# Sparse expert layer: eight-core Trainium2 kernel, routed rows kept by (choice, token) and slots gathered through an index list

## The edit

- `hs`, its 23 zero stores and the 16 scatters of `ao` go. The rows `ao` are stored plainly to `h_d` in token order as each becomes ready.
- VectorE and 16 small matmuls (92 columns each, in the shared stage ahead of `f` = 2) build two index lists: for each slot row its token (`hid`) and its place (choice, token) in the output (`eid`). An empty slot row has an `eid` beyond the bound and is not stored.
- GpSimd gathers the 23 slots from `h_d` by `hid`, in between its weight loads; SyncE read them plainly from `hs` before. The semaphore groups are no longer fours: slots 12 and 13 are a group, 14 to 19 the next.
- The `ash_d` stores move from SyncE's queue to ScalarE's.
- `eo` has 2048 rows in order (choice, token). GpSimd scatters each slot's rows there (ScalarE stored them plainly before); `g1` and `g2` are plain loads, issued in between the next quarter's stores.
- There is a fourth `x_t` buffer, the shared chunks' ring order is changed, and four more weight casts are ahead of the load of Wo.

```diff
+HG = (0,) * 4 + (1,) * 4 + (2,) * 4 + (3,) * 2 + (4,) * 6 + (5,) * 3
-SG = (4, 7, 3, 5, 1, 0, 2, 6)
+SG = (4, 7, 2, 3, 5, 0, 1, 6)
+XB = (0, 1, 2, 3, 0, 1, 2, 0)
...
-        dram("hs", [NSLOT * P, H], BF16, kind="Internal")
+        dram("h_d", [NTOK, H], BF16, kind="Internal")
-            dram(f"eo{q}", [NSLOT * P, 512], F32, kind="Internal")
+            dram(f"eo{q}", [2 * NTOK, 512], F32, kind="Internal")
...
-        e.wait_ge(self.zero_sem, NSLOT * 16)
-        e.wait_ge(self.pos_ready, 1)
-        for tc in range(8):
-            for j in range(2):
-                e.indirect_dma_start(out=d["hs"][:, :], in_=self.ao[tc][:, :],
-                                     out_offset=bass.IndirectOffsetOnAxis(ap=self.pos[:, j * 8 + tc:j * 8 + tc + 1], axis=0),
-                                     in_offset=None).then_inc(self.scat_sem, 16)
+        def slot_in(s):
+            e.indirect_dma_start(out=self.hTs[s][:, :], in_=d["h_d"][:, :], out_offset=None,
+                                 in_offset=bass.IndirectOffsetOnAxis(ap=self.hid[:, s:s + 1], axis=0)).then_inc(self.hts_sem[HG[s]], 16)
...
+        e.wait_ge(self.hid_ready, 1)
+        e.wait_ge(self.o_done, 32)
         for f in range(8):
+            for s in {0: range(0, 8), 2: range(8, 14), 3: range(17, NSLOT)}.get(f, ()):
+                slot_in(s)
             e.wait_ge(self.sgu_done, f + 1)
             sparse(SG[f])
+        e.wait_ge(self.ash_out, 16)
+        slot_in(16)
+        e.wait_ge(self.ash_dma, 16 * 4)
+        slot_in(14)
+        slot_in(15)
...
+        def eo_store(h):
+            q, s = divmod(h, NSLOT)
+            e.wait_ge(self.eo_evac, h + 1)
+            e.indirect_dma_start(out=d[f"eo{q}"][:, :], in_=self.eo_st[h % 6][:, :],
+                                 out_offset=bass.IndirectOffsetOnAxis(ap=self.eid[:, s:s + 1], axis=0), in_offset=None,
+                                 bounds_check=rows, oob_is_err=False).then_inc(self.eo_sem[h % 6], 16)
+        def pair_in(q, tc):
+            n = 8 * q + tc
+            if tc == 0:
+                for i in range(6):
+                    e.wait_ge(self.eo_sem[i], 16 * (((q + 1) * NSLOT - 1 - i) // 6 + 1))
+            if n >= 4:
+                e.wait_ge(self.mix_done, n - 3)
+            for j, buf in enumerate((self.g1, self.g2)):
+                e.dma_start(out=buf[n % 4][:, :],
+                            in_=d[f"eo{q}"][j * NTOK + tc * P:j * NTOK + (tc + 1) * P, :]).then_inc(self.g_sem[n % 4], 16)
...
-        for q in range(4):
-            if q < 3:
+        e.wait_ge(self.hid_ready, 2)
+        for h in range(4 * NSLOT):
+            q, s = divmod(h, NSLOT)
+            eo_store(h)
+            if s == 21 and q < 3:
                 shared_down(q + 1)
-            for i in range(6):
-                e.wait_ge(self.eo_sem[i], 16 * (((q + 1) * NSLOT - 1 - i) // 6 + 1))
-            for tc in range(8):
...
+            if q >= 1 and 6 <= s < 14:
+                pair_in(q - 1, s - 6)
+            if q >= 1 and 10 <= s < 18:
+                e.wait_ge(self.mix_done, 8 * (q - 1) + s - 9)
+                self.out_store(e, 8 * (q - 1) + s - 10)
+        for tc in range(8):
+            pair_in(3, tc)
...
-        for s in range(NSLOT):
-            e.dma_start(out=d["hs"][s * P:(s + 1) * P, :].rearrange("p (a b) -> p a b", b=256),
-                        in_=self.zero[:, 0:256].unsqueeze(1).to_broadcast([P, 8, 256])).then_inc(self.zero_sem, 16)
+        def h_out(tc):
+            e.wait_ge(self.h_ready, tc + 1)
+            e.dma_start(out=d["h_d"][tc * P:(tc + 1) * P, :], in_=self.ao[tc][:, :]).then_inc(self.hd_sem, 16)
...
-        e.wait_ge(self.scat_sem, 16 * 16)
-        e.wait_ge(self.o_done, 32)
-        for s in range(14):
-            slot_in(s)
-        for s in range(17, NSLOT):
-            slot_in(s)
-        for m in range(4, 8):
-            e.wait_ge(self.ash_out, 2 * (m + 1))
-            e.dma_start(out=d["ash_d"][m - 4], in_=self.a_sh[m][:, :]).then_inc(self.ash_dma, 16)
-        slot_in(16)
-        e.wait_ge(self.ash_dma, 16 * 4)
-        slot_in(14)
-        slot_in(15)
```

More of the change, by code:

```diff
@@ L178, in tensors @@
         self.posf = const("posf", 16, F32)
-        self.pos = const("pos", 16, U32)
         self.dl = const("dl", 8, F32)
@@ L220, in tensors @@
         self.rmsw_row = sb("rmsw_row", H, F32, R0)
-        self.x_t = [sb(f"x_t{i}", H, F32, R0 + (1 + i) * 8192) for i in range(3)]
+        self.x_t = [sb(f"x_t{i}", H, F32, R0 + (1, 2, 3, 7)[i] * 8192) for i in range(4)]
         self.aoT = [sb(f"aoT{i}", H, BF16, R0 + 5 * 8192 + i * 4096) for i in range(2)]
@@ L230, in tensors @@
         self.prior = sb("prior", 9 * NE, BF16, 204416)
+        self.i128 = sb("i128", P, F32, 195072)
+        self.ipart = sb("ipart", 1, F32, 195584)
+        self.i23 = sb("i23", NSLOT, F32, 195616)
+        self.itok = sb("itok", 16, F32, 195712)
+        self.ptile = sb("ptile", 16, F32, 195776)
+        self.prow = sb("prow", 16, F32, 195840)
+        self.ipair = sb("ipair", 16, F32, 195904)
+        self.at_slot = sb("at_slot", 16 * 92, BF16, 195968)
+        self.at_row = sb("at_row", 16 * P, BF16, 198912)
+        self.sid = sb("sid", 92, F32, 204800)
+        self.eidf = sb("eidf", NSLOT, F32, 205184)
+        self.hid = sb("hid", NSLOT, U32, 207904)
+        self.eid = sb("eid", NSLOT, U32, 208000)
         self.t1h = [sb(f"t1h{i}", 512, F32, 163840 + i * 2048) for i in range(2)]
@@ L272, in semaphores @@
             sem("sc_done"), sem("exp_out"), sem("pv_done"), sem("ao_out"))
-        self.tile_in = [sem(f"tile_in{i}") for i in range(3)]
+        self.tile_in = [sem(f"tile_in{i}") for i in range(4)]
         self.tile_out = [sem(f"tile_out{i}") for i in range(8)]
@@ L281, in semaphores @@
         self.mask_ready, self.rank_done, self.rank_out = sem("mask_ready"), sem("rank_done"), sem("rank_out")
-        self.pos_ready, self.adr_ready = sem("pos_ready"), sem("adr_ready")
-        self.dl_ready, self.we_ready, self.wts_ready = sem("dl_ready"), sem("we_ready"), sem("wts_ready")
-        self.zero_sem = sem("zero_sem")
+        self.adr_ready = sem("adr_ready")
+        self.dl_ready, self.we_ready = sem("dl_ready"), sem("we_ready")
+        self.hd_sem = sem("hd_sem")
         self.pre_sem = [sem(f"pre_sem{i}") for i in range(3)]
         self.slot_tr, self.slot_dve, self.slot_act = sem("slot_tr"), sem("slot_dve"), sem("slot_act")
-        self.scat_sem = sem("scat_sem")
+        self.hid_ready = sem("hid_ready")
         self.hts_sem = [sem(f"hts_sem{i}") for i in range(6)]
@@ L383, in gpsimd_program @@
         e.dma_start(out=self.bo_row[0:1, :], in_=d["bo"][:, :]).then_inc(self.w_in["wo"], 16)
-        for i in range(18, 30):
+        for i in range(18, 34):
             to_bf16(i)
@@ L388, in gpsimd_program @@
                     in_=d["woT"].rearrange("(k p) m -> p k m", p=P)).then_inc(self.w_in["wo"], 16)
-        for i in range(30, len(W_BF)):
+        for i in range(34, len(W_BF)):
             to_bf16(i)
@@ L396, in gpsimd_program @@
         for f in range(8):
+            if f == 1:
+                e.wait_ge(self.tile_out[3], 16)
+                e.wait_ge(self.stt_done, 4)
             if f == 2:
@@ L400, in gpsimd_program @@
             if f == 3:
-                e.wait_ge(self.o_done, 32)
-            if f == 4:
                 e.wait_ge(self.tile_out[6], 16)
                 e.wait_ge(self.stt_done, 7)
+            if f == 4:
+                e.wait_ge(self.o_done, 32)
             if f == 5:
@@ L411, in gpsimd_program @@
             chunk(SG[f], d["sgu"][f])
-        e.wait_ge(self.zero_sem, NSLOT * 16)
-        e.wait_ge(self.pos_ready, 1)
-        for tc in range(8):
-            for j in range(2):
-                e.indirect_dma_start(out=d["hs"][:, :], in_=self.ao[tc][:, :],
-                                     out_offset=bass.IndirectOffsetOnAxis(ap=self.pos[:, j * 8 + tc:j * 8 + tc + 1], axis=0),
-                                     in_offset=None).then_inc(self.scat_sem, 16)
+        e.wait_ge(self.ht_out, 16)
+        e.wait_ge(self.hd_sem, 16 * 8)
+        e.iota(self.i128[:, :], [[1, P]], base=0, channel_multiplier=0, allow_small_or_imprecise_dtypes=True)
+        e.iota(self.ipart[:, :], [[1, 1]], base=0, channel_multiplier=1, allow_small_or_imprecise_dtypes=True)
+        e.iota(self.i23[:, :], [[1, NSLOT]], base=0, channel_multiplier=0, allow_small_or_imprecise_dtypes=True)
+        e.iota(self.itok[:, :], [[0, 2], [1, 8]], base=0, channel_multiplier=0, allow_small_or_imprecise_dtypes=True)
+        e.iota(self.ipair[:, :], [[1, 16]], base=0, channel_multiplier=0,
+               allow_small_or_imprecise_dtypes=True).then_inc(self.const_ready, 1)
+        def slot_in(s):
+            e.indirect_dma_start(out=self.hTs[s][:, :], in_=d["h_d"][:, :], out_offset=None,
+                                 in_offset=bass.IndirectOffsetOnAxis(ap=self.hid[:, s:s + 1], axis=0)).then_inc(self.hts_sem[HG[s]], 16)
         def sparse(j):
```

(88 more changed lines are left out.)

## What the kernel has to compute

```
x = x + attention(layernorm(x))
ht = rmsnorm(layernorm(x))                       # [tokens, 2048]
topv, topi = top_k(softmax(ht @ router_w), 2)    # 2 of 8 experts
w = topv / sum(topv)
eo = (silu(ht @ w_gate[e]) * (ht @ w_up[e])) @ w_down[e]
moe = w[0] * eo[topi[0]] + w[1] * eo[topi[1]]
shared = (silu(ht @ sw_gate) * (ht @ sw_up)) @ sw_down
x = x + moe + shared
```

## Baseline

| | before |
|---|---|
| median of 3 runs | 1656.17 us (1654.75 to 1659.13) |
| the profiled execution's own time | 1652.7 us |
| its span, slowest core | 1651.1 us (fastest core 1635.8) |
| PE / ACT / DVE / POOL busy | 85% / 36% / 31% / 10% |
| mean granted TensorE clock, core 0 | 0.943 |
| DMA moved in all | 315.98 MB, mean 191 GB/s |
| q0 (software): share of 16 DMA engines | 62.9%, 161.93 MB |
| q1 (SyncE), q10 (ScalarE) | 23.2%, 117.45 MB; 6.0%, 34.69 MB |
| hs<-zero stores | 23 of 512 KB, median 7.5 us to land |
| eo<-eo_st stores | 92 of 256 KB |

### One profiled run, no edit

The page is one execution under the profiler, slowest core; times in us unless marked ns, Lnnn a source line. Parts: engine busy times, 40 slices in busy tenths (PEclk is TensorE's granted clock), DMA queues, the critical chain, the costliest instruction groups (busy, mean ns, idle before and its releaser), DMA issues.

```text
span 1651.1 us, 30076 instructions; the slowest of 8 cores (1635.8 to 1651.1 us)
## 1 busy us (share of the span) xinstructions
PE 1405.7 (85%) x9709; PEld 813.3 (49%) x9709; DVE 510.0 (31%) x1039; ACT 600.8 (36%) x848; POOL 160.3 (10%) x242
## 2 busy tenths in 40 slices
PE   1889966989899989897998789999999988978591
PEld 1344222456566654443444677777777743423230
DVE  5672698611111114354201221111111101212133
ACT  4554764088899981232001331111111121211120
POOL 2000000000000000000300000000000000413053
PEclk9999899999999999998999889999999998988896
DMA  9989999999839999865999948999999999999996
GB/s 233 228 187 145 109 116 111 221 116 110 108 87 181 139 117 121 158 203 113 255 203 266 187 97 168 198 196 205 171 191 181 303 311 286 294 283 307 266 285 198
DMA packets 92074, 315.98 MB, mean 191 GB/s; under 512 B 10784, under 2 KB 38432, under 8 KB 72480
## 3 DMA queue, kind: packets, MB, share of 16 engines
q0 software_dynamic: 30720, 161.93, 62.9%
q1 hardware_dynamic: 45232, 117.45, 23.2%
q10 hardware_dynamic: 15984, 34.69, 6.0%
HBM read 376.82 MB, written 113.80 MB: 297 GB/s over the span
## 4 chain that ended last, share of the span: by engine, by line
PE 60%; DMA 22%; DVE 7%; issue 6%; ACT 3%; POOL 1%; another core or an unknown queue 1%; ACTq 0%; DVEq 0%; POOLq 0%; SPq 0%
PE PS L1221 22%; DMA eo<-eo_st 9%; PE PS L1063 8%; PE PS L1171 7%; PE PS L1083 7%; PE PS L1113 5%; PE PS L976 4%; PE PS L1025 3%; DMA ash_d<-a_sh 3%; DMA base_d<-x_t 2%; DMA a_sp<-a_d 2%; ACT A_T L638 1%; DMA ring<-w_bf 1%; DMA g<-eo,pos 1%; DVE stats L722 1%
## 5 line engine op out<-in xcount | busy, mean ns | idle before, releaser
L1221 PE MATMUL PS<-ring,hTs 128*128 x2944 | 370.0, 271 | 5.7 <-issue 2.1
L1221 PEld LDWEIGHTS PS<-ring,hTs 128*128 128x128 bf16 x2944 | 282.3, 96 | 83.6 <-issue 20.8
L638 ACT ACTIVATE A_T<-PS,ebias 128x1024 bf16<-128x1024 f32 x256 | 262.9, 1112 | 68.8 <-PE PS L1063 67.8
L1221 PE MATMUL PS<-ring,a_sp 128*128 x644 | 162.7, 393 | 28.6 <-DMA ring<-w_bf 15.2
L1083 PEld LDWEIGHTS PS<-V,A_T 128*128 128x128 bf16 x2048 | 139.2, 100 | 76.6 <-issue 26.4
L1083 PE MATMUL PS<-V,A_T 128*128 128x129 bf16 x2048 | 165.1, 225 | 12.5 <-issue 12.1
L688 ACT ACTIVATE sg<-PS 128x128 f32<-128x128 f32 x184 | 51.0, 277 | 316.1 <-PE PS L1221 316.1
L1063 PE MATMUL PS<-q,K 128*128 128x512 bf16 x512 | 156.2, 387 | 6.9 <-issue 2.0
L933 DVE TENSOR_TENSOR at<-sg,PS 128x128 bf16<-128x128 f32 x184 | 52.9, 287 | 323.0 <-ACT sg L688 319.5
L708 ACT ACTIVATE eo_st<-PS 128x512 f32<-128x512 f32 x92 | 54.8, 597 | 228.9 <-DMA eo<-eo_st 145.4
L1113 PE MATMUL PS<-WoT,aoT 128*128 128x512 bf16 x512 | 120.4, 390 | 7.5 <-DVE aoT L826 5.1
(11 more groups left out here) (177 smaller groups left out, 1248.4 us busy)
## 6 DMA issues: line engine op xcount, KB each, us to landing
ring<-wgu POOLq DMA_DIRECT2D x52, 1024.0 KB, 20.9
ring<-w_bf SPq DMA_DIRECT2D x44, 1024.0 KB, 18.1
w_bf<-wdn POOLq DMA_DIRECT2D x32, 1024.0 KB, 29.0
eo<-eo_st ACTq DMA_DIRECT2D x92, 256.0 KB
x_in<-x_full SPq DMA_DIRECT2D x16, 1024.0 KB, 10.3
w_bf<-wgu POOLq DMA_DIRECT2D x12, 1024.0 KB, 28.1
hs<-zero SPq DMA_DIRECT2D x23, 512.0 KB, 7.5
hTs<-hs SPq DMA_DIRECT2D x23, 512.0 KB, 30.8
```

The costliest lines, as they stand in the source:

```text
L638: e.activation(self.A_T[:, third], self.PS[:, half], AF.Exp, bias=self.ebias[:, 0:1], scale=SCL).then_inc(self.exp_out, 1)
L1221: ins = e.matmul(out, stat, self.ring_bytes[:, bass.ds(at + first, 2 * width)].bitcast(BF16), **flags)
```

## Timing with the edit

Run time went down by 2.6%.

The changed kernel takes 1616.19 us (median of 4 runs, fastest 1611.45) against 1657.65 us (median of 4) for the kernel before on the same chip. The ratio is 0.9743, with a 95% interval of 0.9706 to 0.978: 2.2 to 2.9% faster. One of the four runs was disturbed (1706.43 us) and is left out of the ratio.

What follows compares the result with a forecast made beforehand. The prediction took the DMA engines, not TensorE, to set the pace at the two main places, the routed experts' start and the down products. Savings of 17 + 13 + 4 + 2 = 36 us gave 1620 us, range 1592 to 1646.

Steps and rivals of the forecast that it cites:

- down stage: Down products and stores: leaving out 7.3 MB of empty rows frees 27 us of DMA time, half given back; 13 us saved.
- entry: Entry into the routed experts: fewer scatter bytes written earlier, ash_d stores on their own queue, slots 12 and 13 freed; about 17 us.
- a stall of 18.6 us: TensorE's one stall at the start of the routed experts, where DMA share is 0.98; 15 us of it expected back.
- the clock: At the start of the routed experts the clock falls to 0.85; 2 us expected back from it.
- GpSimd's in-order queue: Down products: stores share this queue with pair loads and waits for the mix, taken to give back half of 27 us.
- counter case: GpSimd blocks on the mix in three quarters, late stores stall TensorE some 20 us each; 1680 us; chance of slower 0.08.
- The end: Last part of the kernel, 17.48 of 51 us busy: still loads 4.2 MB but with no indirect issue; 4 us saved.
- The other step that failed: Attention and projection: zero stores and the fourth x buffer lie under these; 2 us saved.

## Review

### Why the prediction was right, and where its terms were off

The forecast was 1620 us with a range of 1592 to 1646; the kernel took 1616.19 us. The main cause of the gain is DMA work taken off two stages in which the DMA engines are full (share 0.98 and 1.00) and TensorE waits for transfers: the scatter of rows ahead of the routed experts, and the stores of empty rows in the down stage. With sixteen like scatters put back into the changed kernel, its entry into the routed experts went from 184.1 to 203.1 us, of 205.2 before; with the empty rows stored again, its down stage went from 256.8 to 270.1 us, of 276.6 before.

The entry was forecast to gain 17 us (15 of a stall of 18.6 us, 2 by the clock). It gained 21.1 us, from first shared product to last turned slot. The size was read off one core: the stall is gone whole, and over the cores its median was 20.6 us (9.0 to 25.6), not 18.6. How much the clock gave was not isolated. The forecast leaned on three parts: fewer bytes, ash_d stores on a queue of their own, and slots 12 and 13 freed of 14 and 15. The two last, made alone on the kernel before, took 4.9 us off the entry, and undone in the changed kernel they cost 0.8. Nearly all of the gain comes from the scatters that are gone, and only in part from their bytes: gathers held back to 844 us with no byte added cost 9.7 us, and with the scatters back it was 9.3 us more (medians; by core the split is uneven). That SyncE waited 48.3 us for the ash_d stores was for the most part a sign of full DMA engines and not the cause: with those stores on ScalarE's queue, TensorE still waited 11.8 us for the slots on the slowest core, 18.9 us on that core before.

The down stage was forecast to gain 13 us: 27 us of DMA time for 7.3 MB at 270 GB/s, half of it given back by GpSimd's in-order queue. It gained 19.8 us. The size of the term was off in both of its parts. Storing the empty rows again cost 13.3 us (18.2 against the shortest stage of a kernel that is alike there), so the bytes were worth half to two thirds of their DMA time. And the queue gave nothing back: with the empty rows stored again and the new queue kept, the stage took 270.1 us, 6.5 less than before, where the forecast had it some 13 longer. That 13 us stood near the 13.3 is luck. These 6.5 us came on top from the rest of the change there (plain pair loads, loads issued in turn with the stores, another queue for the stores). Which of the three it was is open; that spread is also near the 5 us by which the stage differs between kernels that are alike in it.

The counter case was that GpSimd blocks on the mix and holds the stores back, 20 us in each of three quarters. It didn't happen. From 1340 us to the end GpSimd, on core 3, waited 8.2 us for the mix ahead of pair loads and 8.9 us ahead of output stores, and 73.0 us for ScalarE to fill a store buffer; TensorE's wait for store buffers fell from 24.3 to 16.2 us.

The end was forecast to gain 4 us and gained 5.5. Storing the empty rows again took 2.8 of it back.

The other step that failed is the last and smallest, that zero stores and the fourth x buffer lie under attention and projection and are worth 2 us; it left out what the four moved casts would cost. Attention became 11.2 us longer, and the projection stage 6.8 us shorter. The four casts that the change moved ahead of the load of Wo are the cause of the first: with them moved back, attention took 295.4 us, as before (295.9), and the kernel 1600.70 us. So the zero stores, gone in both kernels, were worth nothing that can be seen in attention. The casts are not the cause of the second, since the projection stage stayed at 151.8 us then. For the fourth x buffer speaks that VectorE, before, waited 16.5 us for x tiles in that stage, 15.3 of it at once, and no such wait is among its longest after (core 0 before, core 3 after). SyncE, which loads these tiles, waited there up to 33.9 us at once for the store from the same buffer to land, and 5.1 us after. No run took the buffer alone away, so this is argued. The entry, the down stage and the end gained 12 us more than forecast (21.1, 19.8 and 5.5 for 17, 13 and 4), and this last step 6 us less (a loss of 11.2 less 6.8 for a gain of 2): part of the errors cancelled, and it is by luck that the sum is nearer to the measured time than its terms are to theirs.

### What to carry to other kernels

In a stretch where the DMA share is 1.0 and TensorE waits for transfers, count the DMA work in front of the last transfer that is waited for, and when that transfer can start; the queue it stands in, and the wait that shows up last, mattered less here. Measure such a stage as a sum from its first to its last instruction: the same lost time appeared as a wait for slots, as a wait for ring chunks, or as pauses between matmuls, by kernel and core. Background DMA under a compute-bound stage isn't always free: here the casts cost TensorE 9 to 12 us, while the load of Wo, at a share of 1.06, cost it nothing. Look at the busy time of such a stage after each transfer that is moved into it.

### What the hardware showed that I had not expected

While casts run, TensorE pauses at regular distances with nothing that it waits for in the profile. These are its pauses in a part of attention in the changed kernel, core 3 (start, duration, engine, line, and in brackets the idle time before):

```profile
381.39 0.59 PE L1121 MATMUL PS<-q,K 128*128 128x512 bf16 x2 [2.00 <-issue]
394.96 0.56 PE L1141 MATMUL PS<-V,A_T 128*128 128x129 bf16 x7 [1.57 <-issue]
409.08 0.45 PE L1141 MATMUL PS<-V,A_T 128*128 128x129 bf16 x5 [2.18 <-issue]
423.83 0.59 PE L1121 MATMUL PS<-q,K 128*128 128x512 bf16 x2 [3.06 <-issue]
437.53 0.56 PE L1141 MATMUL PS<-V,A_T 128*128 128x129 bf16 x7 [0.51 <-issue]
```

They come every 14.0 us on average. At the rate of the stretch around them (414 matmuls and 413 weight loads in 50 us) that is 232 instructions. From 327 to 632 us the changed kernel has 10 such pauses ahead of the weighted sums, 20.1 us in all; the kernel before has 6, 12.1 us in all. With those ahead of the scores it is 13 and 25.4 us against 7 and 14.1 us, a difference of 11.3 us; attention took 306.2 and 295.3 us on these two cores (3 and 0). With the casts over and the DMA share at 0.33, TensorE was busy for 49.38 of 50 us, and with the load of Wo at a share of 1.06 for 49.37.

The Trainium skill says in "Runtime: NRT & Kernel Launch", section "Instruction fetch mechanics", that an engine's sequencer fetches its instructions by a DMA queue of its own in blocks of 256, and that the cost of a block's end is mostly hidden. The distance of the pauses is near such a block, and here the cost is not hidden: 1.57 to 3.06 us at four of these five. The page of the profile has a DMA queue for them, which moved 1.57 MB in 96 packets, 16.4 KB each:

```profile
q8 instruction: 96, 1.57, 0.4%
```

That the fetches stand behind the casts in the DMA engines is argued from this and not shown by a run. A full DMA share is at any rate not enough for it, as the load of Wo shows.

The scatters put back cost cores 0 to 3 a wait of 17.8 to 20.0 us for a ring chunk, and cores 4 to 7 longer shared products with such pauses among them (15.3 us in 11 on core 5, there not at regular distances), for nearly the same sum: 202.2 to 204.3 us of entry on the first four, 197.3 to 204.0 on the others. With the gathers held back and no scatters it was alike: core 0 waited 9.9 us for a chunk, and on cores 4 to 7 the shared products took 124 to 132 us. Why the two groups of cores differ is open.
